# Two-layer graph network on one core: the last layer's running maximum read from PSUM ahead of bias and ReLU, a new stage order in the first layer, and an earlier place for the negative means in the node stage

**Profiler page.** One profiled execution on the slowest core, in us unless ns is written; L12 is line 12 of the kernel. 1 busy time (PEld: TensorE's weight loads), 2 busy tenths in 40 slices (PEclk: granted clock), 3 DMA queues, 4 the chain that ended last, 5 costly groups with the idle time before them and its releaser, 6 DMA issues.

```text
span 2474.5 us, 35279 instructions
## 1 busy us (share of the span) xinstructions
PE 1911.2 (77%) x8206; PEld 1187.1 (48%) x8271; DVE 1655.3 (67%) x5641; ACT 1006.0 (41%) x2163; POOL 1542.3 (62%) x1703
## 2 busy tenths in 40 slices
PE   3699999959898898677777777747677677777675
PEld 2488888846556556322222222224444444444442
DVE  5999999968888888767777777714434443443443
ACT  0033333313434434366666666634334334334332
POOL 2067777764444443566666666547777777777774
PEclk9999999979999999899999999968788787887787
DMA  1011111145566565288888888832223333333331
GB/s 50 33 56 67 65 66 61 65 127 166 163 177 173 162 176 185 89 289 298 294 303 299 289 302 290 289 110 69 75 82 84 84 85 88 89 89 89 87 92 53
DMA packets 242131, 353.21 MB, mean 143 GB/s; under 512 B 109307, under 2 KB 167475, under 8 KB 241962
## 3 DMA queue, kind: packets, MB, share of 16 engines
q0 software_dynamic: 65856, 141.45, 18.2%
q10 hardware_dynamic: 54004, 128.11, 14.2%
q1 hardware_dynamic: 122230, 83.20, 13.1%
HBM read 210.72 MB, written 180.54 MB: 158 GB/s over the span
## 4 chain that ended last, share of the span: by engine, by line
DVE 26%; issue 21%; POOL 20%; PE 12%; ACT 9%; DMA 9%; DVEq 1%; SPq 1%; POOLq 1%; ACTq 0%
PE bank L734 7%; POOL node_x_all L502 7%; POOL out_dram L511 6%; POOL gathered_all L502 6%; DMA layer_all<-d_sorted,node_i 4%; ACT node_x_all L929 4%; DMA out_dram<-node_x_all 4%; ACT layer_all L931 3%; DVE layer_all L1278 3%; DVE msg_hot L1018 3%; DVE hot_lo L1023 3%; DVE picked L1103 3%; DVE pay_t L1118 2%; DVE gathered_all L1191 2%; PE bank L745 2%
## 5 line engine op out<-in xcount | busy, mean ns | idle before, releaser
L539 POOL DMA_INDIRECT layer_all<-d_sorted,node_i x392 | 391.3, 998 | 192.9 <-issue 106.3
L502 POOL DMA_INDIRECT gathered_all<-in_x_dram,ends_i x196 | 196.9, 1004 | 248.6 <-DVE ends_i L1140 196.0
L1363 DVE TENSOR_TENSOR_SCAN layer_all<-same_row,layer_all 128x512 f32<-128x512 f32 x98 | 125.6, 1283 | 284.4 <-ACT layer_all L977 284.4
L929 ACT ACTIVATE node_x_all<-bank,neg,inv 128x256 f32<-128x256 f32 x392 | 224.7, 573 | 207.8 <-DVE neg L1309 207.8
L502 POOL DMA_INDIRECT node_x_all<-x_tab,ends_i x196 | 251.6, 1283 | 59.7 <-issue 58.5
L773 PE MATMUL bank<-layer_all,ident 128*128 128x512 f32 x392 | 202.0, 639 | 73.6 <-DVE layer_all L1278 73.5
L494 POOL DMA_INDIRECT sorted<-pay_t,place_i x196 | 193.1, 985 | 87.3 <-issue 80.8
L502 POOL DMA_INDIRECT gathered_all<-x_tab,ends_i x196 | 188.6, 962 | 92.2 <-issue 63.5
L511 POOL DMA_INDIRECT out_dram<-layer_all,tail_i x196 | 199.8, 1019 | 73.0 <-issue 57.9
L931 ACT ACTIVATE layer_all<-bank,neg,inv 128x256 f32<-128x256 f32 x392 | 225.9, 576 | 0.0
L769 PE MATMUL bank<-node_x_all,ident 128*128 128x512 f32 x392 | 202.7, 599 | 18.3 <-DVE bn_tmp L1245 12.7
(11 more groups left out here) (183 smaller groups left out, 3964.2 us busy)
## 6 DMA issues: line engine op xcount, KB each, us to landing
node_x_all<-in_x_dram SPq DMA_DIRECT2D x97, 512.0 KB, 5.4
x_tab<-layer_all ACTq DMA_DIRECT2D x97, 512.0 KB, 3.3
out_dram<-node_x_all ACTq DMA_DIRECT2D x97, 512.0 KB, 5.9
edge<-sorted SPq DMA_DIRECT2D x49, 520.0 KB, 4.3
d_sorted<-layer_all ACTq DMA_DIRECT2D x49, 512.0 KB, 4.8
layer_all<-d_sorted,node_i POOLq DMA_INDIRECT x392
sorted<-pay_t,place_i POOLq DMA_INDIRECT x196, 2.5
gathered_all<-in_x_dram,ends_i POOLq DMA_INDIRECT x196
```

Of the source, the lines that this page charges most:

```text
L502: pool.indirect_dma_start(out=to[:, g, :], out_offset=None, in_=table, in_offset=bass.IndirectOffsetOnAxis(ap=idx[g], axis=0)).then_inc(do ...
L539: pool.indirect_dma_start(out=node_d[0:rows, s, j, :], out_offset=None, in_=d_sorted, in_offset=bass.IndirectOffsetOnAxis(ap=node_i[0:rows ...
L929: act.activation(node_x[0:rows, s, j, :], z(j, rows), ACT.Identity, scale=inv[0:rows, s, 1, j:j + 1], bias=neg[0:rows, s, 1, j:j + 1])
```

**Starting point.**

- time, median of 3 runs: 2476.68 us (2470.63 to 2478.74)
- the profiled execution: its time, its span: 2476.25 us, 2474.5 us
- busy share: PE, DVE, ACT, POOL: 77%, 67%, 41%, 62%
- one tile of the first layer (timeline, 800 to 832 us): 9.29 us
- one tile of the node stage (1300 to 1316 us): 5.79 to 5.86 us
- one tile of the last layer (2000 to 2042 us): 17.1 us
- node stage, 1200 to 1400 us: DMA share, throughput: 0.88, 297 GB/s
- last layer, 1700 to 2400 us: POOL instructions, DMA share, granted TensorE clock: 500, 0.31, 0.80

**Reference program.**

```python
edge_index = stack([src, dst])
# first layer: sum of messages by row (= src), two dense layers, batch norm, residual
msg = x[col] * (silu(rbf @ Wf1 + bf1) @ Wf2 + bf2)
agg = segment_sum(msg, row, N)
h   = silu(agg @ Wu1 + bu1) @ Wu2 + bu2
x   = layernorm(x + x + batchnorm(h))
# last layer: maximum by dst of an edge MLP; nodes without an edge get 0
e   = relu((x[dst] - x[src]) @ theta_w.T + theta_b + x[src] @ phi_w.T + phi_b)
out = segment_max(e, dst, N)
x   = layernorm(x + where(isfinite(out), out, 0))
```

**Modification.** In the last layer the scan over the edges reads the matmul's result in PSUM and ACT applies bias and ReLU to the scan's result; `same_row` holds 0 or -3e38 in place of 1 or 0, and the scan adds it where it multiplied. In the first layer TensorE transposes `same_row` first in a step and DVE multiplies the messages ahead of the scan. In the node stage DVE makes `neg` right behind `inv`, ahead of `node_scale`.

```diff
+    FAR = 3.0e38
+        low = sb("low", [P, 1])
...
-            pipeline(pe, NT, 4, [(3, update_in), (1, messages), (3, update_out), (1, same_rows(L, same_bank0))])
+            pipeline(pe, NT, 4, [(1, same_rows(L, same_bank0)), (3, update_in), (1, messages), (3, update_out)])
...
             def edge_mlp(t):
-                    wait(pe, M["e"], 2 * (t.n - 1) + o + 1)
+                    wait(pe, M["best"], 2 * (t.n - 1) + o + 1)
...
             def best_rows(t):
-                pe.wait_ge(M["best"], 2 * (t.n + 1))
+                pe.wait_ge(M["e"], 2 * (t.n + 1))
...
-            def same_copy(ly, bank, used):
+            def same_copy(ly, bank, used, how=ACT.Copy, **args):
-                    act.copy(same_row[:, s, 1:TE + 1], bank).then_inc(ly["same_row"], 1)
+                    act.activation(same_row[:, s, 1:TE + 1], bank, how, **args).then_inc(ly["same_row"], 1)
...
-                same_copy(M, same_bank1, M["best"])(t)
+                same_copy(M, same_bank1, M["best"], ACT.Identity, scale=FAR, bias=low[:, 0:1])(t)
...
             def relu_e(t):
-                wait(act, M["best"], 2 * (t.n - 1))
+                wait(act, M["best_bank"], 2 * (t.n - 1))
                 for o in range(KC):
-                    act.wait_ge(M["e_bank"], 2 * t.n + o + 1)
-                    act.activation(zt[:, s, o, :], bank[5 + o][:, :], ACT.Relu, bias=cols[:, 4, o:o + 1]).then_inc(M["e"], 1)
+                    act.wait_ge(M["best"], 2 * t.n + o + 1)
+                    act.activation(agg[:, s, o, :], zt[:, s, o, :], ACT.Relu, bias=cols[:, 4, o:o + 1]).then_inc(M["e"], 1)
...
-            pipeline(dve, NT, 4, [(0, lambda t: ends(t, L, OTHER0, 1)), (2, sum_messages), (1, message_rows), (4, d_and_stats),
+            pipeline(dve, NT, 4, [(0, lambda t: ends(t, L, OTHER0, 1)), (1, message_rows), (2, sum_messages), (4, d_and_stats),
                                   (0, lambda t: tails(t, L, KEY0))])
...
-                    (2, node_inverse), (0, node_scale), (2, node_negative), (1, node_stats), (1, of_nodes(row_sums)),
+                    (2, node_inverse), (2, node_negative), (0, node_scale), (1, node_stats), (1, of_nodes(row_sums)),
...
             def max_edges(t):
-                wait(dve, M["best_bank"], 2 * (t.n - 1))
+                wait(dve, M["e"], 2 * (t.n - 1))
...
-                    dve.wait_ge(M["e"], 2 * t.n + o + 1)
-                    first = 0.0 if t.k is None and t.c == 0 else agg[:, 1 - s, o, TE - 1:TE]
-                    dve.tensor_tensor_scan(agg[:, s, o, :], same_row[:, s, 0:TE], zt[:, s, o, :], first, ALU.mult,
+                    dve.wait_ge(M["e_bank"], 2 * t.n + o + 1)
+                    first = 0.0 if t.k is None and t.c == 0 else zt[:, 1 - s, o, TE - 1:TE]
+                    dve.tensor_tensor_scan(zt[:, s, o, :], same_row[:, s, 0:TE], bank[5 + o][:, :], first, ALU.add,
                                            ALU.max).then_inc(M["best"], 1)
```

More of the change, by code:

```diff
@@ L1159, in _ @@
             dve.memset(eps_sq[:, :], EPS * EPS)
+            dve.memset(low[:, :], -FAR)
             dve.memset(acc_d[:, :, :], 0.0)
@@ L1326, in _ @@
             M = l1
-            dve.memset(same_row[:, 0, 0:1], 0.0).then_inc(s_const_v, 1)
+            dve.memset(same_row[:, 0, 0:1], -FAR).then_inc(s_const_v, 1)
             dve.wait_ge(s_const_v, 6)
```

**Outcome.** New time over old: 0.9518, so faster.

The changed kernel takes 2355.09 us (median of 4 runs, 2354.66 to 2358.20) against 2477.27 us before: ratio 0.9518, 95% interval 0.9502 to 0.9534. The profiled execution has a span of 2353.3 us, 121.2 us less than before.

The account below looks back on a forecast made before the run. It took POOL's issues to bound the last layer, DVE's and TensorE's waits the first layer, ACT's wait for neg the node stage. Terms of -65, -37 and -35 us sum to -137 us, 2340 us; range 2295 to 2398.

Parts of the forecast that it names:

- Main cause, last layer: Last layer: the new scan stops slowing POOL's twelve issues, 15.4 us a tile, gain 1.4 us on 48 tiles, -65 us.
- Node stage: Node stage: neg right behind the reciprocal shortens ACT's loop to some 4.5 us; 5.45 us a tile, -35 us over 98 tiles.
- 5.8 us of the forecast: Node stage: the time a tile that the prediction took for the kernel before.
- 5.45: Node stage: us a tile predicted after the change, above 5.2 for POOL's four issues, with DMA share already 0.88.
- First layer: First layer: DVE's 1.19 us and TensorE's 1.03 us waits close, 9.29 to 8.5 us a tile, -37 us.

**Why the prediction was right, and where it missed.**

The forecast was -137 us to 2340 us; 2355.09 us is -122 us. The time lies in the range, with the last layer and the node stage close to their terms; one term of three, the first layer's, was mis-sized. Two of the forecast's products are a little low as written: 1.4 us on 48 tiles are 67 us and not 65, and from 9.29 to 8.5 us on 49 tiles are 39 us and not 37.

**Main cause, last layer: right.** The forecast said that POOL, which issues twelve indirect DMAs a tile with nothing but issue time between them, was held up by the running maximum on VectorE while that scan read both operands from SBUF, and would be free of it with one operand in PSUM: -65 us. The loop went from 848.5 to 782.3 us, -66.2. With the old order (bias and ReLU, then scan) and only the ReLU's result kept in PSUM, the kernel took 2410.59 us and this loop 783.2 us, so it is the operand's place and not the new order that pays. How the hold works can be read from the timeline before, which has in the same tile the next scan and the issue under it:

```profile
2004.25 1.28 DVE L1363 TENSOR_TENSOR_SCAN layer_all<-same_row,layer_all 128x512 f32<-128x512 f32 x1 [2.15 <-ACT layer_all L977]
2004.41 1.88 POOL L502 DMA_INDIRECT node_x_all<-x_tab,ends_i  x1 [0.30 <-issue]
```

Scans that ran from 2000.81 to 2002.09 us and from 2004.25 to 2005.53 us met issues that began at 2001.02 and 2004.41 us and took 1.83 and 1.88 us; both ended 0.76 us after the scan's end. So the issue is not slowed in proportion, it goes on when the scan is over. The Trainium skill (SBUF — State Buffer, Who interferes with whom) states that "A DVE instruction with two SBUF inputs contends with a GpSimd instruction that reads SBUF", and that one with at most one SBUF input outside the 2-port modes does not; the trace agrees, 1.83 us under the old scan and 0.95 us under the new one.

**Node stage: right in cause, close in size, in part by luck.** The forecast said that the normalisation's wait for the negative means would shrink, that the engines' loop would come down to 4.5 us, and that the DMA engines and POOL's issues would then keep the stage above it: -35 us. The wait fell from 2.1 to 1.0 us a tile, and the stage from 615.0 to 582.5 us, -32.5. Nothing else was changed in this stage, and with only the last layer changed it took 615.6 us. The 5.8 us of the forecast was read from three quick tiles and the 5.45 chosen between 5.2 and 5.8, not worked out; between first and last issue a tile went from 6.01 to 5.70 us, so both were over 0.2 us low and the step between them held. The new limit is the DMA traffic: its share rose from 0.88 to 0.92, and with only a quarter of the second store written the stage took 540.1 us, 5.30 us a tile, near POOL's 5.2. The 4.5 us itself shows in no run; these 5.30 us say only that the loop is no longer than that.

**First layer: the mis-sized term.** The forecast let both waits close, VectorE's 1.19 us for the copied row and TensorE's 1.03 us for the messages, down to TensorE's 8.3 us a tile, and added only 0.2 us for gathers that "land only just in time": 8.5 us, -37 us. Measured were 8.74 us, against 9.27 before, and -22.1 in all. Both waits did close and the floor was right: with the gathers a step earlier a tile took 8.35 us with TensorE busy 379 of 380 us. But the gathers' landing cost 0.4 us and not 0.2: moved ahead of the scan, the multiplication waits for its gathers in 24 of some 43 tiles, 25.7 us in all. One such step of the changed kernel:

```profile
790.72 0.16 DVE L1142 SCALAR_TENSOR_TENSOR ends_i<-edge 128x4 int32<-128x4 f32 x1
790.79 1.22 DVE L1194 TENSOR_TENSOR gathered_all<-gathered_all,edge 128x1024 f32<-128x1024 f32 x1
...
791.65 1.18 POOL L504 DMA_INDIRECT gathered_all<-in_x_dram,ends_i  x1 [5.47 <-DVE ends_i L1142]
...
795.47 1.67 DVE L1185 SCALAR_TENSOR_TENSOR acc_earlier<-layer_all,is_last,acc_earlier 128x256 f32<-128x256 f32 x4
...
795.63 1.13 POOL L504 DMA_INDIRECT gathered_all<-in_x_dram,ends_i  x1 [0.30 <-issue]
...
799.83 1.23 DVE L1194 TENSOR_TENSOR gathered_all<-gathered_all,edge 128x1024 f32<-128x1024 f32 x1 [0.89 <-DMA gathered_all<-in_x_dram,ends_i]
```

The indices were ready at 790.88 us, the last of the four issues was over at 796.76 us, and the multiplication began at 799.83 us: some 9 us from the indices to the landed data, 0.89 us more than VectorE took to be ready for them. Part of that is of the change's own making: the first issue fell under the multiplication of the tile before and the last under another instruction with its operands in SBUF, and they took 1.18 and 1.13 us in place of 0.95, 0.41 us together. Between 650 and 765 us every second tile goes so, and the multiplication then waits 0.75 to 0.93 us; the tiles between, with four issues of 0.95 us, have no wait. No run takes the held issues away alone, so their share stays an estimate. With the messages put back behind the scan the kernel took 2334.89 us: the early row alone closes both waits, and the early multiplication gave back some 20 us.

**What to carry to other kernels.**

Where GpSimd's issue of indirect DMAs is the limit, look for VectorE instructions with two SBUF operands above the long issues, and feed one operand from PSUM if the data passes through there anyway: the instruction itself takes as long, and GpSimd stops waiting. When two waits stand in one step, find which is the cause of the other before both are attacked; here reordering TensorE's list was enough, and the second reordering, on VectorE, traded a cured wait for a gather that had no slack. Before a gather's consumer is moved forward, add up the gather's way from index to landing against one step, and look at whether the consumer in its new place falls on the next gathers' issues.

**What the runs showed of the hardware.**

An elementwise multiplication with both operands in SBUF holds an issue as the scan does. Timeline of the kernel before, first layer:

```profile
824.90 0.94 POOL L502 DMA_INDIRECT gathered_all<-in_x_dram,ends_i  x1 [0.30 <-issue]
825.89 1.20 DVE L1191 TENSOR_TENSOR gathered_all<-gathered_all,edge 128x1024 f32<-128x1024 f32 x1
826.15 1.76 POOL L502 DMA_INDIRECT gathered_all<-in_x_dram,ends_i  x1 [0.30 <-issue]
```

The issue that begins 0.26 us into the multiplication takes 1.76 us and ends 0.82 us after it, close to the 0.76 us of the scans; the one before it took 0.94 us. It costs nothing there: POOL waits 172.6 of 380 us for indices in that loop anyway, and no engine waits for its gathers. With the gathers a step earlier in the first layer, more of their issues met such an instruction: their median rose from 946 to 1155 ns, and the loop was still 21 us shorter than in the changed kernel. So a held issue cost time in the last layer, where issuing was the limit, and probably in the changed first layer, where an instruction waited for the gather's landing; where neither holds, it was free.
